# A two-layer transformer kernel on eight cores: a new order for all five queues and for the PSUM tiles

### What does this kernel compute?

```python
xn = layernorm(x)
x = x + L0_attn(xn) + L0_ffn(xn)
xn = layernorm(x)
x = x + L1_attn(xn) + L1_ffn(xn)

# L0_attn: 16 heads of 8, window of 128 keys, softmax; beside it 64 pooled latent keys (4 heads of 8);
#   gate = sigmoid(local @ gl_w + remote @ gr_w); mixed = gate * local + (1 - gate) * remote; mixed @ out_w
# L0_ffn: a second layernorm; gamma = max |.| over ALL 32 sequences; clip to gamma; ternary weights
# L1_attn: q, k mapped by exp (cosh, sinh); dist = arccosh(max(tq tk - sq sk, 1 + 1e-7));
#   softmax(-dist**2 / sqrt(8)) over causal keys (4 x 128 x 128 blocks, read as half sequences); spike mask
# L1_ffn: silu(h @ w1) * (h @ w2) -> gelu(@ h1) -> gelu(@ h2) -> @ w3
```

### What does the change do?

The calls on all five queues are put in a new order, and the places of the PSUM tiles with them. Every call stays on the engine that it was on. Three details are not order alone: `maxima_t` waits for another unit of the maxima (the one that comes last in the new order), the wait for the constants moves from ahead of ScalarE's first table load into `clear_queries`, and ScalarE has 27 written table loads instead of 24.

```diff
+LAST_MAXIMA = (4, 5, 4, 3)
 BANK_USES = { ... }   # all five lists in a new order, some tiles in another buffer of their kind
...
             def maxima_t(layer, s):
-                    use(f"max{UNITS - 1}", s).wait_drained(pe)
+                    use(f"max{LAST_MAXIMA[s]}", s).wait_drained(pe)
```

The DMA queue's start:

```diff
             load("early")
+            load_chunk(0)
             load("first")
             load_x()
-            load_chunk(0)
             load_chunk(1)
             load_chunk(2)
             load_chunk(3)
+            load_deep(1)
+            load_scales()
+            write_parts(0, 0)
+            load("near")
+            unstack(0, 0)
+            load("first_bf")
+            shift_ones()
+            load_ternary()
+            load_deep(0)
             load("rest")
-            load("near")
-            load_scales()
-            load("first_bf")
-            load_ternary()
-            write_parts(0, 0)
-            load_deep(1)
-            unstack(0, 0)
-            shift_ones()
-            load_deep(0)
-            write_parts(0, 1)
             stack_maxima(0, 0)
             stack_maxima(0, 1)
+            write_parts(0, 1)
```

VectorE's start (later parts of its list are changed in the same manner, by one to ten places):

```diff
+            constants()
             value_weights()
+            chunk_moments(0)
+            chunk_scales(0)
             latent_gates()
             moments0()
-            constants()
             scales()
+            normed(0)
             scales_again()
-            normed(0)
-            chunk_moments(0)
             chunk_moments(1)
-            chunk_scales(0)
+            chunk_moments(2)
+            normed(2)
+            pool_tokens(0)
             chunk_scales(1)
-            normed(2)
-            chunk_moments(2)
+            chunk_scales(2)
             chunk_moments(3)
```

GpSimd, whole lists shortened to what moves past other steps:

```diff
             normed_again(0)
-            residual0(0)
+            clear_values()
             normed_again(2)
             split(0, 0)
-            clear_values()
             normed(1)
             normed_again(1)
+            normed(3)
+            residual0(0)
+            residual0(1)
+            normed_again(3)
+            deep_weights(0)
             split(0, 1)
-            clear_values1()
-            residual0(1)
-            normed(3)
-            deep_weights(0)
-            residual0(2)
...
             sum_cosh(0, 1)
+            sum_cosh(0, 3)
             sum_minima(0)
-            sum_cosh(0, 3)
...
-            values1(1)
             sum_cosh(1, 4)
             sum_minima(1)
+            values1(1)
+            residual1(1)
+            residual1(2)
+            residual0(3)
...
+            square_log(2, 1)
             square_log(2, 3)
             square_log(2, 2)
-            square_log(2, 1)
```

The ends of ScalarE's and TensorE's lists:

```diff
             S.preload_act_table_set(GELU)
             gelu3(2)
+            y1_copied(2)
+            gelu2(3)
             S.preload_act_table_set(LOG_EXP)
-            log(3, 3)
             weights1(3, 0)
+            log(3, 4)
             weights1(3, 2)
-            log(3, 4)
-            weights1(3, 1)
             values_shifted(3)
             weights1(3, 3)
-            y1_copied(2)
+            weights1(3, 1)
             weights1(3, 4)
-            S.preload_act_table_set(GELU)
-            gelu2(3)
             attended1(3)
             y1_copied(3)
+            S.preload_act_table_set(GELU)
             gelu3(3)
...
             squares_by_key(3, 4)
-            project_out(2)
+            feed3(3, 0)
             attend(1, 3, 0)
             attend(1, 3, 1)
-            feed3(3, 0)
+            feed3(3, 1)
             attended_t(1, 3)
-            feed3(3, 1)
             feed3(3, 2)
             y1_t(3)
             feed3(3, 3)
```

More of the change, by code:

```diff
@@ L484, in _ @@
             unstack(0, 2)
+            load("rest_bf")
             write_parts(1, 0)
-            unstack(1, 0)
             stack_maxima(2, 0)
             stack_maxima(2, 1)
+            unstack(1, 0)
             write_parts(0, 3)
@@ L497, in _ @@
             write_parts(1, 3)
+            unstack(1, 3)
             store(0)
-            unstack(1, 3)
             store(1)
@@ L963, in _ @@
+            normed(2)
+            pool_tokens(0)
             chunk_scales(1)
-            normed(2)
-            chunk_moments(2)
+            chunk_scales(2)
             chunk_moments(3)
-            chunk_scales(2)
+            half_most(0)
             half_normed(3)
+            latent_projections(0)
+            chunk_scales(3)
+            values0(0)
             half_normed(5)
-            ternary_magnitudes()
-            pool_tokens(0)
-            half_most(0)
+            half_normed(4)
@@ L973, in _ @@
+            half_most(1)
+            half_most(2)
             layer1_weights()
[L974 to L978, removed]
             deep_weights(1)
-            half_most(2)
-            half_most(3)
             window_maxima(0, 0)
+            window_maxima(0, 1)
+            window_maxima(0, 3)
             window_maxima(0, 5)
             window_maxima(0, 2)
+            half_most(3)
@@ L999, in _ @@
             latent_projections(1)
+            latent_maxima(1)
+            last_weights()
             remote_bias(0)
-            latent_maxima(1)
-            pool_tokens(2)
+            latent_sums(1)
+            window_maxima(1, 0)
+            window_maxima(1, 3)
             attended(0, 0)
-            latent_sums(1)
+            attended(0, 1)
             values0(1)
-            attended(0, 1)
-            window_maxima(1, 0)
-            window_maxima(1, 5)
+            window_maxima(1, 4)
@@ L1011, in _ @@
             mix(0)
-            window_maxima(1, 3)
-            window_maxima(1, 4)
+            window_maxima(1, 1)
             window_maxima(1, 2)
-            window_maxima(1, 1)
+            pool_tokens(2)
+            window_maxima(1, 5)
             layer0_out(0)
-            pool_tokens(3)
[L1018 to L1022, removed]
+            moments1(0)
+            remote_bias(1)
@@ L1023, in _ @@
+            latent_projections(2)
+            shift_lo("mT", 0, 1)
+            normed1(0)
+            pool_tokens(3)
             latent_maxima(2)
+            latent_sums(2)
+            latent_scaled(2)
             projected1(0, 1)
-            latent_sums(2)
             projected1(0, 0)
-            latent_scaled(2)
             minkowski(0)
             latent_projections(3)
+            spikes(0)
             gate_values(0, "f1_0")
+            gate_values(0, "f1_2")
             latent_maxima(3)
-            spikes(0)
@@ L1033, in _ @@
-            gate_values(0, "f1_2")
             attended(1, 0)
             attended(1, 1)
+            window_maxima(2, 0)
+            window_maxima(2, 1)
             embedding(0)
             gate_logits(1)
+            window_maxima(2, 2)
             gated_norm(1)
             mix(1)
+            window_maxima(2, 5)
+            window_maxima(2, 3)
+            window_maxima(2, 4)
             split(1, 0)
-            window_maxima(2, 0)
             layer0_out(1)
-            window_maxima(2, 1)
@@ L1069, in _ @@
             minima(0)
-            attended(2, 1)
+            sum_cosh(0, 2)
             window_maxima(3, 0)
             window_maxima(3, 1)
+            gate_logits(2)
+            window_maxima(3, 5)
+            gated_norm(2)
             window_maxima(3, 4)
[L1074 to L1077, removed]
             mix(2)
+            spikes(1)
+            window_maxima(3, 2)
             sum_cosh(0, 4)
+            window_maxima(3, 3)
@@ L1096, in _ @@
             gate_values(2, "f1_0")
+            spiked_norm(0)
+            embedding(2)
             gate_values(2, "f1_2")
-            embedding(2)
-            spiked_norm(0)
+            values0(3)
             split(1, 2)
-            attention_out(0)
+            remote_bias(3)
             clamp_cosh(1, 0)
-            clamp_cosh(1, 4)
+            clamp_cosh(1, 2)
             heads_reduced(1, 0)
             heads_reduced(1, 1)
+            heads_reduced(1, 2)
+            clamp_cosh(1, 4)
@@ L1121, in _ @@
             gated_norm(3)
             mix(3)
+            output(0)
             clamp_cosh(2, 1)
-            clamp_cosh(2, 3)
+            square_log(1, 4)
             shift_lo("mT1", 1, 1)
             layer0_out(3)
+            moments1(3)
             heads_reduced(2, 0)
-            moments1(3)
+            normed1(3)
+            clamp_cosh(2, 3)
+            square_log(1, 3)
+            projected1(3, 1)
+            projected1(3, 0)
+            clamp_cosh(2, 4)
+            minkowski(3)
@@ L1144, in _ @@
             embedding(3)
-            spikes(3)
-            sum_cosh(2, 2)
             sum_cosh(2, 3)
             split(1, 3)
+            sum_cosh(2, 0)
+            sum_cosh(2, 1)
+            sum_cosh(2, 2)
             square_log(2, 0)
             shift_lo("mT1", 1, 2)
+            gate_values(3, "f1_0")
+            gate_values(3, "f1_2")
             spiked_norm(1)
             sum_cosh(2, 4)
-            gate_values(3, "f1_2")
             square_log(2, 4)
```

(376 more changed lines are left out.)

135 lines of the change are left out of this document (50 added, 85 removed), and 37 rows, old and new, of the table BANK_USES.

### What does the profiler show before the change?

The page is one execution under the profiler, slowest core; times in us unless marked ns, Lnnn a source line. Parts: engine busy times, 40 slices in busy tenths (PEclk is TensorE's granted clock), DMA queues, the critical chain, the costliest instruction groups (busy, mean ns, idle before and its releaser), DMA issues.

```text
span 308.0 us, 7026 instructions; the slowest of 8 cores (303.0 to 308.0 us)
## 1 busy us (share of the span) xinstructions
PE 239.4 (78%) x2766; PEld 187.9 (61%) x2766; DVE 231.5 (75%) x475; ACT 214.1 (70%) x317; POOL 131.3 (43%) x172
## 2 busy tenths in 40 slices
PE   0042578778869999987699896999983799999985
PEld 0022454645445778765377785787963587889874
DVE  2599997987997578579969874999996935987211
ACT  0239885784324743269688895999998989999901
POOL 2039019549202840447883751864407090325000
PEclk9999975799996999999969997999997879999999
DMA  6999995015610424544100071450000081000000
GB/s 163 310 330 320 243 245 173 2 33 106 157 52 0 101 37 139 138 139 107 36 0 2 2 227 48 141 139 0 2 3 0 7 244 45 2 2 20 2 19 17
DMA packets 33157, 28.91 MB, mean 94 GB/s; under 512 B 1476, under 2 KB 30692, under 8 KB 32484
## 3 DMA queue, kind: packets, MB, share of 16 engines
q1 hardware_dynamic: 33124, 28.46, 33.2%
HBM read 19.48 MB, written 8.91 MB: 92 GB/s over the span
## 4 chain that ended last, share of the span: by engine, by line
PE 48%; DVE 22%; ACT 8%; DMA 8%; issue 6%; POOL 4%; SPq 1%; DVEq 0%; ACTq 0%; POOLq 0%
PE pu L2207 11%; PE pav L2207 7%; DMA k_st<-scr 3%; PE pm L2228 3%; DMA scr<-parts 3%; DVE zmin L685 3%; DMA x<-in_x_own 3%; DVE nmax L705 2%; ACT prob L1548 2%; PE pu L1970 2%; PE pav L2013 2%; PE pu L2013 2%; PE pav L1986 2%; DVE pst L575 2%; DVE zs L908 2%
## 5 line engine op out<-in xcount | busy, mean ns | idle before, releaser
L685 DVE TENSOR_REDUCE zmin<-zc 128x8 f32<-128x1024 f32 (+1 forms) x20 | 23.8, 1212 | 0.3
L1287 POOL TENSOR_TENSOR zs<-zc,zs 128x1024 f32<-128x1024 f32 x7 | 16.6, 2367 | 16.6 <-ACT zc L1607 16.6
L2207 PE MATMUL pu<-hid,h1t 128*128 128x256 f32 x96 | 22.7, 383 | 0.5 <-DVEq L926 0.4
L1606 ACT ACTIVATE zs<-zc 128x1024 f32<-128x1024 f32 x20 | 20.9, 1046 | 0.1
L705 DVE TENSOR_REDUCE nmax<-pu 128x4 f32<-128x768 f32 (+1 forms) x18 | 17.5, 993 | 4.6 <-PE pu L1902 4.6
L1292 POOL TENSOR_TENSOR zs<-zs 128x1024 f32<-128x1024 f32 x7 | 14.2, 2046 | 15.6 <-ACT zs L1649 15.6
L1607 ACT ACTIVATE zc<-zc 128x1024 f32<-128x1024 f32 x20 | 20.8, 1042 | 0.0
L1649 ACT ACTIVATE zs<-zs 128x1024 f32<-128x1024 f32 x20 | 20.5, 1045 | 0.0
L1548 ACT ACTIVATE prob<-pu 128x1024 f32<-128x1024 f32 x17 | 16.9, 1026 | 4.5 <-PE pu L1970 4.5
L2207 PEld LDWEIGHTS pu<-hid,h1t 128*128 128x128 f32 x96 | 17.5, 190 | 3.5 <-DVEq L926 0.7
L2054 PE MATMUL pm<-pack_early,xn 128*128 128x128 f32 x16 | 3.8, 325 | 18.8 <-POOL xf L1226 16.7
(11 more groups left out here) (313 smaller groups left out, 762.7 us busy)
## 6 DMA issues: line engine op xcount, KB each, us to landing
scr<-parts SPq DMA_DIRECT2D x16, 192.0 KB, 2.6
scr<-parts SPq DMA_DIRECT2D x8, 384.0 KB, 3.3
zc<-in_x_all SPq DMA_DIRECT2D x2, 1024.0 KB, 13.2
zs<-in_x_all SPq DMA_DIRECT2D x2, 1024.0 KB, 16.2
scr<-parts SPq DMA_DIRECT2D x16, 128.0 KB, 3.1
q_st<-scr SPq DMA_DIRECT2D x8, 256.0 KB, 5.0
k_st<-scr SPq DMA_DIRECT2D x8, 256.0 KB, 5.7
q_st<-scr SPq DMA_DIRECT2D x4, 512.0 KB, 4.9
```

The costliest lines, as they stand in the source:

```text
L685: V.tensor_reduce(out=dst, in_=src, axis=AX_X, op=ALU.min).then_inc(min_taken.sem, 1)
L1287: G.tensor_tensor(zs[:, c], zc[:, c], zs[:, c], ALU.add).then_inc(sum_done[n], 1)
L1606: S.activation(low, z, ACT.Sqrt, bias=(MIN_COSH - 1.0) / 2, scale=0.5)
L2207: last = PE.matmul(u.ap[:, c * T:(c + 1) * T], w[:, k, c * P:(c + 1) * P], src[:, k, :], start=(k == 0), stop=(k == HC - 1))
```

### What were the times without the change?

| | before |
|---|---|
| time, median of 3 | 308.1 us |
| profiled execution: time and span of its slowest core | 308.0 us |
| spans of the eight cores | 303.0 to 308.0 us |
| PE / PEld busy | 239.4 (78%) / 187.9 us (61%) |
| DVE busy | 231.5 us (75%) |
| ACT busy | 214.1 us (70%) |
| POOL busy | 131.3 us (43%) |
| DMA | 28.91 MB, mean 94 GB/s |
| chain that ended last | PE 48%, DVE 22%, ACT 8%, DMA 8%, issue 6%, POOL 4% |

### What was expected?

The prediction took the kernel to be bound by five in-order queues that release one another. Its sum: 308.1 - 2 (front) - 0.5 (overlap) + 2 (table loads) - 1.9 (end) = 305.7 us, range 299 to 313.

### Faster or slower?

Slower: a run takes 1.6% more time than it did.

| | before | changed |
|---|---|---|
| time, median of 4 | 308.52 us | 313.02 us |
| ratio, 95% interval | | 1.0162 (1.0117 to 1.0207) |
| span of the profiled execution | 308.0 us | 311.2 us (cores 304.6 to 311.2) |
| VectorE / ScalarE busy | 231.5 / 214.1 us | 236.3 / 218.0 us |
| GpSimd busy | 131.3 us | 128.0 us |

A forecast was written before the change was run, and what follows sets the result against it.

The forecast's parts named there:

- the overlap of GpSimd and VectorE: Squares on GpSimd and VectorE: excess over their minimum times under 3 us in all, mostly off the chain; -0.5 us.
- the lack of slack: Middle of the kernel: ScalarE busy 38.5 of 40 us in both stretches from 200 to 280 us.
- a late step at the head of a queue: Strongest way to end slower: late step in the middle, table loads in full 3.8 us, new waits some 2; about 312 us.
- The front: Up to first `window_scores`: stacks load sooner, 3.3 us; 1 us charged for later x; less VectorE weight work; -2 us.
- Three more table loads: Middle: three more ScalarE loads of 1.28 us, partly in its full stretch; +2 us of 3.8.
- The end: `feed3(3, 0)`, about 1.9 us of TensorE, moves ahead of the last attention product, where TensorE waits for ScalarE; -1.9 us.

### Why was the prediction wrong?

Forecast were 305.7 us and a range of 299 to 313; measured 313.0, slower by 4.5 us.

**The step that failed: the overlap of GpSimd and VectorE, put at -0.5 us.** It was judged by 17 squares of the kernel before, whose medians sit at their minimum on both engines, and priced as a small saving. Other steps were not looked at, though the kernel before has such a hold on its own chain, 1.99 us instead of 0.17 at 150.28 us. The change does save on GpSimd: summed over all instructions, what they take beyond the shortest of their form falls from about 10.6 to 7.5 us per core, while the same sum of VectorE rises from about 9.3 to 13.3. But it put `values1(1)`, two `residual1` and `residual0(3)` in one row ahead of two squares, on top of VectorE's chain for the gate of sequence 3. The subtraction there took 5.57 us instead of 0.43 on every core, while GpSimd ran 9.3 us without a pause. This hold of VectorE by GpSimd is the main cause. With one wait added on GpSimd, so that the subtraction passes, the changed kernel was only 0.5% slower than the kernel before, not 1.6%. With those four steps grouped in the same way in the kernel before, and nothing else changed, it became 2.2% slower; with its pause filled by other products, 2.6%. With the four steps back in their old places the changed kernel was still 1.1% slower, as the chain then met GpSimd's squares and lost 1.7 and 1.3 us in two steps. The Trainium skill, SBUF — State Buffer, section "SBUF: two separate sides", says that VectorE's steps with two SBUF inputs and GpSimd's steps that read SBUF contend for one pair of ports as an exclusive lock. The traces agree: the product beside it with an input in PSUM kept its 0.42 us.

**Why the hold was not absorbed.** The gate is a chain: subtraction, scaling, addition, transpose, projection, layer 0's output, the second normalisation. Around it (200 to 240 us) ScalarE had 38.5 busy us of 40 and no reserve; it got 35.3 in the changed kernel, and 38.8 with the one wait added on GpSimd. TensorE lost time twice: it waited 3.3 us for the chain, and about the end of that wait its granted clock fell to 0.5 for some 4.3 us (mean of the eight cores), which costs at most 2.1 us of its work (an estimate from these two numbers). With the four steps grouped in the kernel before, the way from the gate's mix to layer 0's output took 6.1 us instead of 3.6 for this reason.

The prediction had named the lack of slack, and "a late step at the head of a queue" as the way to end slower at 312 us. That this is near the 313.0 measured is luck. Its sum has 3.8 us for the table loads in full, of which the one that was tried cost nothing, and 2 us for new waits, where the hold alone is 5.1 us; and it did not name VectorE waiting for GpSimd.

**The front, put at -2 us: not worth anything.** It was priced by 0.8 MB less ahead of the load of the stacks, 3.3 us. But in the median of the cores TensorE's first scores started no earlier, at 46.1 us against 45.9. VectorE reached the first output of layer 0 3.1 us later (87.0 against 83.9), with a second hold on the way at some 75 us: a step of 0.17 us took 2.29 on six of the eight cores. By the third output the two kernels were level (165.2 against 164.9).

**Three more table loads, put at +2 us.** The last one, 1.28 us with ScalarE idle around it, cost nothing: with it moved to an earlier wait the kernel stayed at 1.0155 against 1.0162, because TensorE's last product ended within 0.05 us of it. The other two were not tried alone. They may be part of the half per cent that is left once the hold is gone. With the hold gone VectorE also took 6.2 us from the gate's mix to layer 0's output, where it had taken 3.6, with the output of sequence 0 put between and 1.62 us of waiting for TensorE's product for it; that price was only read from the trace.

**The end, put at -1.9 us: the size was right.** From the first product of the last attention to the end of the span TensorE took 15.8 us instead of 17.7. It was paid for ahead of that: with the hold gone the last weights of ScalarE still ended 2.0 us later than before (289.4 against 287.5), `gelu2(3)` of 1.0 us now being ahead of them.

### What carries over to other kernels?

Before a run of GpSimd steps is closed up, look at what VectorE does in that stretch: a pause of GpSimd of 2.9 us that looked like waste was where VectorE's SBUF-only steps passed. The total overlap of two engines says little; what counts is the longest row of GpSimd steps without a pause that covers a chain of short VectorE steps, and one wait at the right place can be cheaper than the hold. To find such a hold, compare the maximum with the median within each group of one form, not the groups' means.

### What did the runs show of the hardware?

A VectorE step with its inputs in SBUF can wait longer than for one GpSimd instruction. In the changed kernel the subtraction was passed over at the ends of four GpSimd instructions in a row (three of 0.6 us and a square of 1.9 us) and got through only behind the fifth, a second square, when GpSimd had nothing more to do: 5.57 us in all. In the kernel with the filled pause each step got through at the first such end, after 0.8 to 2.0 us; in the one with the four steps grouped the first was passed over while instructions of 0.6 us followed one another, the second got through between two squares and the third behind the last. The step at 75 us in the changed kernel was passed over twice while GpSimd's instructions of 0.6 us followed one another. What decides it is open; no run here varied the length of GpSimd's steps alone. The same page of the Trainium skill (SBUF — State Buffer, "SBUF: two separate sides") has the lock held "for the whole instruction"; that fits the second form, and the first goes beyond it, so the measurement decides.

Not only steps with two inputs were held. The increment `gexp<-gexp`, 128x32 in float32 with one input in SBUF, took 1.25 us instead of 0.18 under GpSimd's products, on all eight cores.

The holding goes both ways: of GpSimd's sums (L1289 of the changed kernel) the median takes 2397 ns and the longest 3259. The one at 205.96 us took 2.93 us, and until 206.66 us VectorE was at a sum of the same kind.

TensorE's clock fell at a wait. In the four kernels in which TensorE waited 3.3 to 5.0 us for the gate's chain (the changed one, that one with the earlier table load, and the kernel before with its pause filled and with the four steps grouped), its granted clock fell to 0.5 on every core, between 2.7 us ahead of the end of the wait and 0.9 us behind it. In the four in which it waited 1.2 us or less there (the kernel before, the changed one with the wait added on GpSimd, that one with the earlier table load too, and the changed one with the four steps back), it stayed at 1.00 on every core until `layer0_out(3)`.
